# Mixture-of-experts stage on one core: row weights and token numbers of the next expert formed at the head of an expert

**Trace summary.** The page is one execution under the profiler, slowest core; times in us unless marked ns, Lnnn a source line. Parts: engine busy times, 40 slices in busy tenths (PEclk is TensorE's granted clock), DMA queues, the critical chain, the costliest instruction groups (busy, mean ns, idle before and its releaser), DMA issues.

```text
span 2930.0 us, 73209 instructions
## 1 busy us (share of the span) xinstructions
PE 2809.9 (96%) x26626; PEld 2144.8 (73%) x26626; DVE 2071.8 (71%) x5461; ACT 1709.2 (58%) x4291; POOL 1799.9 (61%) x2188
## 2 busy tenths in 40 slices
PE   6999999999999999669999999999999999999998
PEld 5888888888888888546776767677676776767676
DVE  5888888888888888646657566665756666575664
ACT  5888888888888888524444444444444444444443
POOL 3666666666666666545655556565555656555564
PEclk9999999999999999889999999999999999999999
DMA  2443333333333333265666667686665666656562
GB/s 72 113 117 91 91 90 87 89 89 91 89 90 91 91 88 88 71 127 111 123 128 115 118 118 120 122 122 128 110 124 114 121 126 118 123 117 124 111 122 32
DMA packets 506300, 308.80 MB, mean 105 GB/s; under 512 B 354508, under 2 KB 454580, under 8 KB 505908
## 3 DMA queue, kind: packets, MB, share of 16 engines
q1 hardware_dynamic: 436820, 221.48, 32.3%
q0 software_dynamic: 69120, 82.62, 19.8%
HBM read 164.67 MB, written 76.02 MB: 82 GB/s over the span
## 4 chain that ended last, share of the span: by engine, by line
PE 53%; DVE 2%; issue 1%; ACT 1%; DMA 1%; POOL 1%; SPq 0%; ACTq 0%; POOLq 0%; DVEq 0%
PE ps_s L735 9%; PE ps_s L737 8%; PE ps_s L736 8%; PE ps_t L737 6%; PE ps_t L735 6%; PE ps_t L736 6%; PE ps_v L737 3%; PE ps_v L735 3%; PE ps_v L736 3%; ACT sb_g L684 1%; PE ps_c L737 1%; PE ps_c L736 1%; PE ps_c L735 1%; DVE sb_h_lo L1233 1%; DVE sb_z L1253 0%
## 5 line engine op out<-in xcount | busy, mean ns | idle before, releaser
L684 ACT ACTIVATE sb_g<-ps_s,sb_b1e 128x512 f32<-128x512 f32 (+1 forms) x768 | 458.7, 602 | 411.5 <-PE ps_s L737 331.7
L583 ACT ACTIVATE sb_xg<-ps_s,sb_mn 128x77 f32<-128x77 f32 x2048 | 469.3, 341 | 161.1 <-DVE sb_mn L1020 158.9
L735 PE MATMUL ps_s<-sb_xT,sb_w_hi 128*128 128x512 f16 (+1 forms) x1536 | 520.7, 339 | 42.0 <-DMA sb_xT<-sb_xg 25.1
L546 POOL DMA_INDIRECT sb_xg<-token_rows,sb_gidx x320 | 363.6, 1136 | 299.5 <-DVE sb_gidx L1214 211.7
L536 POOL DMA_INDIRECT out_x<-sb_y,sb_toki x320 | 507.4, 1585 | 63.4 <-issue 63.4
L736 PE MATMUL ps_s<-sb_xT,sb_w_hi 128*128 128x512 f16 (+1 forms) x1536 | 518.4, 338 | 0.0
L737 PE MATMUL ps_s<-sb_xT,sb_w_lo 128*128 128x512 f16 (+1 forms) x1536 | 518.4, 337 | 0.0
L1233 DVE TENSOR_TENSOR sb_h_lo<-sb_g,sb_h_hi 128x512 f16<-128x512 f32 (+1 forms) x768 | 460.9, 600 | 26.3
L694 ACT ACTIVATE sb_y<-sb_z,sb_eww 128x256 f32<-128x256 f32 x320 | 162.6, 508 | 536.9 <-DVE sb_z L1253 534.2
L460 POOL TENSOR_TENSOR sb_xg<-sb_xg,sb_gp 128x616 f32<-128x616 f32 x256 | 355.3, 1388 | 158.0 <-ACT sb_xg L583 153.3
L735 PE MATMUL ps_t<-sb_w_hi,sb_h_hi 128*128 128x256 f16 x1536 | 418.7, 273 | 0.0
(11 more groups left out here) (174 smaller groups left out, 6709.2 us busy)
## 6 DMA issues: line engine op xcount, KB each, us to landing
sb_w1st<-in_w SPq DMA_DIRECT2D x32, 1024.0 KB, 5.2
sb_w2st<-in_w SPq DMA_DIRECT2D x32, 1024.0 KB, 5.8
sb_xin<-in_x SPq DMA_DIRECT2D x64, 256.0 KB
sb_res<-in_x SPq DMA_DIRECT2D x64, 256.0 KB, 3.2
out_x<-sb_x SPq DMA_DIRECT2D x64, 256.0 KB, 3.2
token_rows<-sb_rows SPq DMA_DIRECT2D x64, 256.0 KB, 2.7
sb_kblk<-sb_kc SPq DMA_DIRECT2D x512, 9.6 KB, 1.9
sb_xg<-token_rows,sb_gidx POOLq DMA_INDIRECT x320, 4.3
```

Source lines behind the costliest of these rows:

```text
L546: pool.indirect_dma_start(xg[:, j, :], None, token_rows, bass.IndirectOffsetOnAxis(gidx[:, par, j:j + 1], 0)).then_inc(gathered[j], 16)
L583: ins = act.activation(ex[:, j % 2, SK * h:SK * h + SK], ps_s[:, h // HB, SK * (h % HB):SK * (h % HB) + SK], ACT.Exp, bias=mn[:, j % 2, h: ...
L684: act.activation(g32[:, f % 2, 0:n], up_bank(f)[:, 0:n], ACT.Gelu, bias=b1e[:, par, f:f + 1], scale=1.0 / WS).then_inc(gelu_done, 1)
L735: pe.matmul(o, a_hi, b_hi, start=first, stop=False)
```

**Old kernel.**

| what | before |
|---|---|
| time, median of three runs | 2931.94 us |
| time of the profiled execution | 2931.82 us |
| its span | 2930.0 us |
| TensorE matmul busy | 2809.9 us (96%) |
| VectorE busy | 2071.8 us (71%) |
| GpSimd busy | 1799.9 us (61%) |
| ScalarE busy | 1709.2 us (58%) |

**Computes.**

```python
C = int(math.ceil(T * K / E * CF))          # T = 16384, K = 2, E = 32, CF = 1.2: 1229 rows
probs = jax.nn.softmax(xt @ gate_w + gate_b, axis=-1)
top_w, top_i = jax.lax.top_k(probs, K)
w = top_w / jnp.sum(top_w, axis=-1, keepdims=True)
...
xe = jnp.zeros((E, C, D), x.dtype).at[flat_e, pos_d].add(x_rep, mode='drop')
he = jax.nn.gelu(jnp.einsum('ecd,edf->ecf', xe, w1) + b1[:, None, :], approximate=False)
ye = jnp.einsum('ecf,efd->ecd', he, w2) + b2[:, None, :]
...
y = (y_flat.reshape(T, K, D) * w[..., None]).sum(axis=1)
```

**Change tried.**

`weights_of_rows(e + 1)` moves on VectorE from behind the splits of group 0 of expert `e` to the very start of expert `e`. The token numbers, gather indices and row weights get three copies in place of two. The words of the slot table get two buffers with a semaphore each; SyncE loads those of experts 0 and 1 together at the start, and then those of expert `e + 1` where it loaded those of expert `e`.

```diff
+NW_SLOTS = 3
-        words = sb("words", [P, NST, NWORDS])
+        words = sb("words", [P, 2, NST, NWORDS])
-        gidx = sb("gidx", [P, 2, NST], I32)
+        gidx = sb("gidx", [P, NW_SLOTS, NST], I32)
...
+            def load_words(e):
+                if e < E:
+                    if after(e - 1):
+                        sp.wait_ge(eww_done, e - 1)
+                    sp.dma_start(words[:, e % 2, :, :], words_d[e]).then_inc(words_loaded[e % 2], 16)
...
                 if e == 0:
-                    sp.dma_start(words[:, :, :], words_d[0]).then_inc(words_loaded, 16)
+                    load_words(0)
+                    load_words(1)
...
                 sp.wait_ge(w2l_done, e)
-                sp.wait_ge(eww_done, e)
                 sp.dma_start(w2st[:, :, :], w2_d[e]).then_inc(w2_loaded, 16)
                 sp.dma_start(b2in[:, :], b2_d[e]).then_inc(b2_loaded, 16)
-                sp.dma_start(words[:, :, :], words_d[e]).then_inc(words_loaded, 16)
+                load_words(e + 1)
...
-            def weights_of_rows(e, par):
-                dve.wait_ge(words_loaded, 16 * (e + 1))
-                if after(e - 1):
+            def weights_of_rows(e):
+                slot, w = e % NW_SLOTS, words[:, e % 2, :, :]
+                dve.wait_ge(words_loaded[e % 2], 16 * (e // 2 + 1))
+                if after(e - 2):
                     for i in range(NY):
-                        dve.wait_ge(added[i], 16 * (NST // NY) * (e - 1))
+                        dve.wait_ge(added[i], 16 * (NST // NY) * (e - 2))
+                if after(e):
+                    dve.wait_ge(eww_done, e)
...
             def one_expert(e, par, more):
+                if more:
+                    weights_of_rows(e + 1)
                 for g in range(2):
...
                     for f in range(FC):
                         split_h(e, g, f)
                         if g == 0 and f == 0 and after(e):
                             add_b2(e - 1, 1 - par, NST - 1)
-                    if more and g == 0:
-                        weights_of_rows(e + 1, 1 - par)
```

More of the change, by code:

```diff
@@ L220, in moe_kernel @@
         w2_lo = sb("w2_lo", [P, 2, FC, D], F16)
-        words = sb("words", [P, NST, NWORDS])
+        words = sb("words", [P, 2, NST, NWORDS])
         xg = xg_all[:, :].rearrange("p (j w) -> p j w", j=NST)
-        gidx = sb("gidx", [P, 2, NST], I32)
+        gidx = sb("gidx", [P, NW_SLOTS, NST], I32)
         xT = xT_all[:, :].rearrange("p (k q) -> p k q", k=4)
-        toki = sb("toki", [P, 2, NST], I32)
+        toki = sb("toki", [P, NW_SLOTS, NST], I32)
         ew = sb("ew", [P, 4, NST])
-        eww = sb("eww", [P, 2, NST])
+        eww = sb("eww", [P, NW_SLOTS, NST])
         b2in = sb("b2in", [P, D])
@@ L282, in moe_kernel @@
         slot_done, idx_done, tok_done = sem("slot_done"), sem("idx_done"), sem("tok_done")
-        words_loaded, w1_loaded, w2_loaded = sem("words_loaded"), sem("w1_loaded"), sem("w2_loaded")
+        words_loaded, w1_loaded, w2_loaded = [sem(f"words_loaded{i}") for i in range(2)], sem("w1_loaded"), sem("w2_loaded")
         w1h_done, w1l_done, w2h_done, w2l_done = sem("w1h_done"), sem("w1l_done"), sem("w2h_done"), sem("w2l_done")
@@ L535, in add_tile @@
                 pool.tensor_tensor(spare[:, j:j + 1], spare[:, NST:NST + 1], spare[:, NST + 1:NST + 2], ALU.add).then_inc(carried, 1)
-                pool.indirect_dma_start(out, bass.IndirectOffsetOnAxis(toki[0:n, par, j:j + 1], 0), y[0:n, i, :], None,
+                pool.indirect_dma_start(out, bass.IndirectOffsetOnAxis(toki[0:n, e % NW_SLOTS, j:j + 1], 0), y[0:n, i, :], None,
                                         compute_op=ALU.add).then_inc(added[i], 16)
@@ L546, in gather_rows @@
                         pool.indirect_dma_start(xg[:, j, :], None, token_rows,
-                                                bass.IndirectOffsetOnAxis(gidx[:, par, j:j + 1], 0)).then_inc(gathered[j], 16)
+                                                bass.IndirectOffsetOnAxis(gidx[:, e % NW_SLOTS, j:j + 1], 0)).then_inc(gathered[j], 16)
             def one_expert(e, par):
@@ L694, in y_out @@
                 act.activation(y[0:n, j % NY, :], z[0:n, j % NZ, :], ACT.Copy,
-                               scale=eww[0:n, par, j:j + 1]).then_inc(y_done, 1)
+                               scale=eww[0:n, e % NW_SLOTS, j:j + 1]).then_inc(y_done, 1)
             def high_w1(e, par):
@@ L1206, in split_w2 @@
                 dve.scalar_tensor_tensor(w2_lo[:, par, :, :], w2st[:, :, :], WS, w2_hi[:, par, :, :], ALU.mult, ALU.subtract).then_inc(w2l_done, 1)
-            def weights_of_rows(e, par):
-                dve.wait_ge(words_loaded, 16 * (e + 1))
-                if after(e - 1):
+            def weights_of_rows(e):
+                slot, w = e % NW_SLOTS, words[:, e % 2, :, :]
+                dve.wait_ge(words_loaded[e % 2], 16 * (e // 2 + 1))
+                if after(e - 2):
                     for i in range(NY):
-                        dve.wait_ge(added[i], 16 * (NST // NY) * (e - 1))
[L1214 to L1218, removed]
+                        dve.wait_ge(added[i], 16 * (NST // NY) * (e - 2))
+                if after(e):
+                    dve.wait_ge(eww_done, e)
+                dve.tensor_scalar(gidx[:, slot, :], w[:, :, 0], float(T - 1), None, ALU.min).then_inc(gidx_done, 1)
+                dve.tensor_copy(toki[:, slot, :], w[:, :, 0]).then_inc(toki_done, 1)
+                dve.tensor_scalar(ew[:, 0, :], w[:, :, 2], cst[:, C_E + e:C_E + e + 1], 1.0 / WS, ALU.is_equal, ALU.mult)
+                dve.tensor_scalar(ew[:, 1, :], w[:, :, 1], 1.0, None, ALU.add)
+                dve.tensor_scalar(ew[:, 2, :], w[:, :, 1], -1.0, 1.0, ALU.mult, ALU.add).then_inc(ew_done, 1)
                 dve.wait_ge(ew_done, 3 * e + 1)
@@ L1222, in weights_of_rows @@
                 dve.wait_ge(ew_done, 3 * e + 2)
-                dve.scalar_tensor_tensor(ew[:, 0, :], words[:, :, 1], 1.0 / WS, ew[:, 0, :], ALU.mult, ALU.add).then_inc(ew_done, 1)
+                dve.scalar_tensor_tensor(ew[:, 0, :], w[:, :, 1], 1.0 / WS, ew[:, 0, :], ALU.mult, ALU.add).then_inc(ew_done, 1)
                 dve.wait_ge(ew_done, 3 * e + 3)
-                dve.tensor_tensor(eww[:, par, :], ew[:, 0, :], ew[:, 3, :], ALU.mult).then_inc(eww_done, 1)
+                dve.tensor_tensor(eww[:, slot, :], ew[:, 0, :], ew[:, 3, :], ALU.mult).then_inc(eww_done, 1)
             def split_h(e, g, f):
@@ L1280, in _ @@
             split_w2(0, 0)
-            weights_of_rows(0, 0)
+            weights_of_rows(0)
             for e in range(E):
```

**Forecast.** It took the experts' stage as bound by TensorE. Removing a gap from 31 experts gave 4.7 to 10 us, earlier gathers nothing, word loads perhaps cost a microsecond: about 6 us gained, so 2926 us, between 2917 and 2934.

**After the run.** About level: a run takes 0.34% less time than it did.

The changed kernel took 2921.84 us (median of six runs, 2919.62 to 2925.23), beside 2932.28 us of the kernel before (six runs): a ratio of 0.9966, 95% interval 0.9955 to 0.9976, a gain of 10.4 us. It is faster, and by about 0.3%.

The account below looks back on a forecast made before the run.

Parts of the forecast that it names:

- one gap in each of 31 experts: TensorE's gap in the up products while VectorE forms row weights; removing it was to give most likely about 6 us.
- its lower bound of 4.7: Low end of the gain from removing TensorE's gap: 31 x 0.15 = 4.7 us, by the starts of products.
- The chain of row weights, 1.18 us, fits into VectorE's idle time at the head of an expert.: VectorE idles 1.76 us between last down tile's copy and first cast; the chain fits with half a microsecond spare.
- That takes 0.15 to 0.32 us from each of 31 experts, 4.7 to 10 us.: Moving the row weights removes TensorE's gap behind the full GELU buffers, gaining 31 x 0.15 to 31 x 0.32 us.
- The lower figure: TensorE's loss at the gap by product starts, about 0.15 us an expert, 4.7 us over 31 experts.
- The upper figure: TensorE's loss by its wait behind ScalarE's GELU, about 0.3 us an expert, 10 us over 31 experts.
- The wait of 10.2 us in 32 times: TensorE's only repeated wait in the experts' stage, taken as the first up product behind ScalarE's GELU.
- The earlier gathers bring nothing more.: GpSimd's gathers start up to 6.4 us earlier, but TensorE doesn't wait for gathered rows after the first expert.
- Loading two experts' words together costs a microsecond before the first gather.: The two word loads at the kernel's start may cost a microsecond before the first gather.
- The strongest way to the other side, casts slowed beside the gathers, 25 us.: Gathers beside group 0's splits slow ten casts an expert by 0.08 us; if VectorE falls behind TensorE, about 2951 us.
- the expert of the forecast: The expert whose timeline was read: row weights from 2006.78 us, TensorE's gap from 2009.75 to 2010.11 us.

**Why the prediction was right, and which of its steps failed.**

The time fell by 10.4 us, from 2932.28 to 2921.84 us. The main cause is one stall of TensorE in the first expert, 5.6 us by the starts of its products; the second cause is small gaps in the later experts, 4.8 us in 30 of them. With the early load of two experts' words alone the kernel took 2924.5 us, 5.6 us less than before on the same chip; with the row weights moved to the head of the expert alone, 2925.58 us, 4.5 us less. The forecast of 2926 us and its range from 2917 to 2934 held, but its sum had other terms than the chip: about 6 us from one gap in each of 31 experts, and no stall in the first. That the later experts gave 4.8 us, near its lower bound of 4.7, is luck, since half of that came from the earlier gathers, which it put at nothing. That the time stayed in the range is in part luck too, since over half of the gain was a stall that it did not have. The gain was 0.34% (0.24 to 0.45 by the interval) and fell in the class, faster by over 0.3%, to which the forecast gave a chance of 0.24; it gave 0.68 to a change within 0.3%.

- *The chain of row weights, 1.18 us, fits into VectorE's idle time at the head of an expert.* Right. After the change the chain stands between the copy of the last down tile and the first cast, and 0.47 us of idle time are left.
- *That takes 0.15 to 0.32 us from each of 31 experts, 4.7 to 10 us.* The size failed. The lower figure came from one expert, whose two starts were 0.36 us apart; over 30 experts they were 0.291 us apart in the mean, where 0.215 is the pace, so the gap was worth 0.08 us and group 1 gave 2.5 us in all. The upper figure was a misreading. The wait of 10.2 us in 32 times lies almost whole near the head of group 2, behind ScalarE's weighting of a tile, and after the change it is 10.2 us in 32 times still. A copy of the chain put back at the old place, with all the rest changed, brought 1.6 of the 2.5 us back.
- *The earlier gathers bring nothing more.* Failed. They gave 2.3 us in group 2 of 30 experts: with the gathers held back to about their old start and the chain at the head, 1.8 us came back, and with the gathers early and a copy of the chain at the old place, nothing. TensorE waits for no gathered row there; but gathers that end earlier let GpSimd add the first output tiles earlier, and the add of the fourth tile no longer starts among VectorE's close casts and subtractions of group 2. Before, one of these took longer beside that add in 29 of 30 experts, a subtraction (0.41 to 0.45 in place of 0.375 us) or a cast (0.45 in place of 0.27 us), 2.36 us together; after, none did. No run moved that add alone.
- *Loading two experts' words together costs a microsecond before the first gather.* The cost was 0.4 us at most, and the step missed what the load takes away, 5.6 of the 10.4 us. Before, the words of expert 1 stood in SyncE's queue behind 2 MB of its weights and were there 7.6 us after their issue; VectorE waited 4.04 us for them in front of the splits of group 1, TensorE stood for 4.02 us, and then ran seven products at a granted clock of 0.51. Group 1 of the first expert took 15.77 us before and 10.14 us after. The trace of before has this wait, in the stretch ahead of 1320 us that the forecast did not look at.
- *The strongest way to the other side, casts slowed beside the gathers, 25 us.* It did not come. The casts of 512 columns in group 0, which now run beside the gathers, took 0.438 us in the mean both before and after. One of them took 0.51 us before, too, at 2000.53 us in the expert of the forecast, 6.7 us ahead of the first gather; so a cast of 0.51 us was no sign of a gather. In group 1 the mean fell from 0.501 to 0.427 us. With the gathers held beside group 1 but without the chain there it was 0.427 us; with the gathers early and the chain copied to its old place, 0.477. The longer casts of group 1 came with the chain, behind which VectorE ran late and without a pause, and not with the gathers alone.

```profile
2000.53 0.51 DVE L1231 CAST sb_h_hi<-sb_g 128x512 f16<-128x512 f32 x1
```

On the words behind the weights, the Trainium skill says ("DMA: Bandwidth & Descriptors", section "Queues, rings and completion order") that each DMA engine consumes one queue's descriptors in ring order. This trace agrees: 7.6 us behind 2 MB, against 2.8 us (1250.26 to 1253.04) for the first words at the head of the queue.

On the slow products behind the stall, the Trainium skill says ("TensorE: Matmul & The Clock Gate", section "What's actually happening"): "the default state is throttled, and activity releases the throttle." This trace agrees: a granted clock of 1.00 ahead of the 4.02 us of idle, 0.51 from 1287.0 to 1290.5 us, and 1.00 again after that.

**What to carry to other kernels.**

Read the head of a pipelined stage apart from its steady state: a wait that happens once can be worth more than a gap that comes back in every iteration, and a small load that an in-order engine needs soon belongs ahead of the large loads in the queue. Before a total of waits is put down to one place, find one of them in the timeline, since one line of a kernel serves several stages. Take the size of a recurring gap from many iterations, by starts against the regular pace, not from one.

**What the runs showed of the hardware that was not expected.**

In group 1, neither GpSimd's gathers nor VectorE's lateness was seen to make a cast of 512 columns longer by itself. With gathers beside it and VectorE on time, after the change, it took 0.427 us in the mean of 30 experts. With a copy of the chain put ahead of it, VectorE ran late and without a pause: three of the eight casts then took 0.55 us beside the gathers, two others there kept 0.42, and the first one behind the last gather took 0.42 as well. In group 2 the longer instructions came with the start of GpSimd's add of the fourth output tile: where it started 1.83 to 1.90 us after the group's first product, one instruction of VectorE was longer by 0.03 to 0.18 us in 29 of 30 experts (before), and where it started at 1.60 us none was (after). What decides between these was not tried.
